# Shared PSUM banks for row maxima and inter-stage pieces in a four-layer attention megakernel

### What does this kernel compute?

```python
x = x + masked_softmax_attention(layernorm(x))     # stage MASKED: key >= query
x = x + picked_linear(layernorm(x))
x = x + rbf_attention(layernorm(x))                # stage RBF: exp(-dist2 * sigma), no softmax
x = x + picked_linear(layernorm(x))
x = x + relative_position_attention(layernorm(x))  # stage REL: softmax, rel_shift of a second term
x = x + linear_plus_pooled(layernorm(x))
x = x + rope_attention(layernorm(x))               # stage ROPE: softmax over rotated q and k
x = x + linear_plus_pooled(layernorm(x))
```

### Which lines change?

`ring` gets a seventh bank and `pm` goes. In rounds that make maxima, units of maxima, the turned row maximum and the pieces take turns, in the order of TensorE's program, on four banks (`ring[0, 1, 2, 6]`); each waits for what stood four places before it in that order, be it maxima (VectorE) or a piece (VectorE or ScalarE). Pieces in the wide rounds of RBF use `ring[6]` alone, and the first units after the wide rounds wait for earlier pieces as well. The plan moves a piece by one tick where its copy would fall on the first or last edge of the wide rounds. In MASKED and ROPE, where ScalarE normalises, its copy of a turned half is issued between its normalising steps when the plan has it earlier than the last of them. The diff, cut to its core (the same replacement of `pm` by the piece's bank is left out at the other copies):

```diff
+WIDE_ENDS = ROUNDS[HEADS].tick, ROUNDS[2 * HEADS - 2].tick
...
+        tick += tick + 1 in WIDE_ENDS
...
+def turns():
+
+    due = {AT[name]: name for name in FILL if 0 <= name[1] < INTERVALS}
+    order = []
+    for rd in ROUNDS.values():
+        for u in range(rd.slots):
+            if u < len(rd.qk):
+                order.append(rd.maxes + u + (0 <= rd.turn < u))
+            if u == rd.turn:
+                order.append(rd.turned())
+            if not rd.wide and rd.tick + u in due:
+                order.append(due[rd.tick + u])
+    return order
+
+
+TURNS = turns()
+PLACE_OF = {who: at for at, who in enumerate(TURNS)}
+SHARED = (0, 1, 2, 6)
+
+
+def fills_to(tick):
+
+    return sum(AT[name] < tick for name in FILL)
...
-        ring = ps("ring", [P, 6, HALF])
+        ring = ps("ring", [P, 7, HALF])
         ppv = ps("ppv", [P, HALF])
-        pm = ps("pm", [P, HALF])
...
-            k = FILL[name] % 7
-            return pm if name[1] >= 0 or k == 0 else ring[:, k - 1]
+            if name[1] < 0:
+                return ring[:, (FILL[name] - 1) % 7]
+            return shared(name) if name in PLACE_OF else ring[:, 6]
+
+        def shared(who):
+
+            return ring[:, SHARED[PLACE_OF[who] % len(SHARED)]]
+
+        def left(who):
+
+            at = PLACE_OF[who] - len(SHARED)
+            if at < 0:
+                return s_pc, FILL["fill", -1, 0, "va", 1] + 1
+            if TURNS[at] in FILL:
+                return s_pc, FILL[TURNS[at]] + 1
+            return s_sm, TURNS[at] + 1
...
                     pe.wait_ge(s_sm, rd.maxes)
                     pe.wait_ge(s_exp, rd.exps)
+                    pe.wait_ge(s_pc, fills_to(rd.tick))
                 elif s == RBF and not rd.wide and ROUNDS[n - 1].wide and u < 3:
                     pe.wait_ge(s_exp, rd.exps)
+                    pe.wait_ge(s_pc, fills_to(rd.tick))
                 elif e >= 3:
                     pe.wait_ge(s_exp, e - 2)
...
-                if item >= 3:
-                    pe.wait_ge(s_sm, item - 2)
-                else:
-                    pe.wait_ge(s_pc, FILL["fill", -1, 0, "va", 1] + 1)
-                if rd.s == RBF and ROUNDS[rd.n - 1].wide and u < 3:
-                    pe.wait_ge(s_exp, rd.exps)
-                bank = ring[:, item % 3]
+                pe.wait_ge(*left(item))
+                bank = shared(item)
...
-                    if i == 0 and item >= 3:
-                        pe.wait_ge(s_sm, item - 2)
+                    if i == 0:
+                        pe.wait_ge(*left(item))
...
                     pe.wait_ge(s_pc, FILL[name])
+                    if name in PLACE_OF:
+                        pe.wait_ge(*left(name))
...
+            def turn_taken(j, i, t, h):
+
+                act.wait_ge(s_pf, FILL["fill", j, i, t, h] + 1)
+                nc.scalar.activation(xnT[:, h * HALF:(h + 1) * HALF], bank_of(("fill", j, i, t, h))[:, :], ACT.Copy).then_inc(s_pc, 1)
+
             def normalise(j, i, w, b, earlier):
                 for t in range(NT):
+                    if t and AT["xn" + w, j, i, t - 1] <= AT["take", j, i, "t" + w, 0] < AT["xn" + w, j, i, t]:
+                        yield AT["take", j, i, "t" + w, 0]
+                        turn_taken(j, i, "t" + w, 0)
                     yield AT["xn" + w, j, i, t]
...
+                    if h == 0 and normalised_by_scalar(j) and AT["take", j, i, t, 0] < AT["xn" + t[1], j, i, NT - 1]:
+                        continue
                     yield AT["take", j, i, t, h]
-                    act.wait_ge(s_pf, FILL["fill", j, i, t, h] + 1)
-                    nc.scalar.activation(xnT[:, h * HALF:(h + 1) * HALF], bank_of(("fill", j, i, t, h))[:, :], ACT.Copy).then_inc(s_pc, 1)
+                    turn_taken(j, i, t, h)
```

More of the change, by code:

```diff
@@ L964, in unit_both @@
                 low, high = slice(0, ROW), slice(ROW, P)
-                scores, tops = bank_kq(rd, u), ring[:, item % 3]
+                scores, tops = bank_kq(rd, u), shared(item)
                 for i in range(max(len(rd.kq[u]), len(rd.qk[u]))):
@@ L998, in turn_max @@
                 item = rd.turned()
-                if item >= 3:
-                    pe.wait_ge(s_sm, item - 2)
-                pe.transpose(ring[:, item % 3].bitcast(BF16)[0:3 * NT, 0:P], mparts[:, (rd.n + 1) % 2].rearrange("p a t -> p (a t)"),
+                pe.wait_ge(*left(item))
+                pe.transpose(shared(item).bitcast(BF16)[0:3 * NT, 0:P], mparts[:, (rd.n + 1) % 2].rearrange("p a t -> p (a t)"),
                              identb[:, :]).then_inc(s_s, 1)
@@ L1087, in starts @@
                                 pe.wait_ge(s_sq, 2 * (i - RBF * B) + g // 2 + 1)
-                            mm = pe.matmul(pm[32 * g:32 * g + 32, :], minus_sigma[:, :],
+                            mm = pe.matmul(bank_of(name)[32 * g:32 * g + 32, :], minus_sigma[:, :],
                                            work[:, g // 2, g % 2 * HALF:(g % 2 + 1) * HALF],
@@ L1097, in starts @@
                         for t in range(NT):
-                            mm = pe.matmul(pm[:, t * H:(t + 1) * H], proj[:, 1, t * P:(t + 1) * P], heads_of[:, :],
+                            mm = pe.matmul(bank_of(name)[:, t * H:(t + 1) * H], proj[:, 1, t * P:(t + 1) * P], heads_of[:, :],
                                            start=True, stop=True)
@@ L1251, in starts @@
                         act.wait_ge(s_pf, FILL["fill", j, i, "nm", 0] + 1)
-                        nc.scalar.activation(norms[:, 0], pm[:, :], ACT.Copy).then_inc(s_pc, 1)
+                        nc.scalar.activation(norms[:, 0], bank_of(("fill", j, i, "nm", 0))[:, :], ACT.Copy).then_inc(s_pc, 1)
                     if s == REL:
@@ L1257, in starts @@
                             nc.scalar.activation(view(H * i)[:, 4 * h:4 * h + 4, :, 0:D],
-                                                 pm[:, :].rearrange("p (t h d) -> p t h d", t=4, h=H), ACT.Copy).then_inc(s_pc, 1)
+                                                 bank_of(("fill", j, i, "va", h))[:, :].rearrange("p (t h d) -> p t h d", t=4, h=H), ACT.Copy).then_inc(s_pc, 1)
             def finishes():
@@ L1378, in copy_max @@
                     dve.wait_ge(s_ldm[prev % SLOTS], places_to(prev))
-                dve.tensor_copy(mrow[:, :], ring[:, rd.turned() % 3].bitcast(BF16)[0:3 * NT, 0:P]).then_inc(s_sm, 1)
+                dve.tensor_copy(mrow[:, :], shared(rd.turned()).bitcast(BF16)[0:3 * NT, 0:P]).then_inc(s_sm, 1)
             def statistics(name, w, count, b, first=0, end=NT + 1):
@@ L1409, in turned_norm @@
                     dve.wait_ge(s_pf, FILL["fill", j, i, t, h] + 1)
-                    dve.tensor_copy(xnT[:, h * HALF:(h + 1) * HALF], pm[:, :]).then_inc(s_pc, 1)
+                    dve.tensor_copy(xnT[:, h * HALF:(h + 1) * HALF], bank_of(("fill", j, i, t, h))[:, :]).then_inc(s_pc, 1)
             def project(j, i, s):
@@ L1419, in project @@
                         dve.wait_ge(s_pf, FILL["fill", j, i, "pr", 2 * n + h] + 1)
+                        bank = bank_of(("fill", j, i, "pr", 2 * n + h))
                         for slot, col in targets:
@@ L1422, in project @@
                             if col is None:
-                                ins = dve.tensor_copy(o, pm[:, :])
+                                ins = dve.tensor_copy(o, bank[:, :])
                             else:
-                                ins = dve.tensor_scalar(o, pm[:, :], cols[:, col:col + 1], None, ALU.add)
+                                ins = dve.tensor_scalar(o, bank[:, :], cols[:, col:col + 1], None, ALU.add)
                         ins.then_inc(s_pc, 1)
@@ L1456, in starts @@
                             dve.tensor_copy(view(H * i)[:, 4 * h:4 * h + 4, :, 0:D],
-                                            pm[:, :].rearrange("p (t h d) -> p t h d", t=4, h=H)).then_inc(s_pc, 1)
+                                            bank_of(("fill", j, i, "va", h))[:, :].rearrange("p (t h d) -> p t h d", t=4, h=H)).then_inc(s_pc, 1)
                     if i == 0:
@@ L1482, in starts @@
                         dve.wait_ge(s_pf, FILL["fill", j, i, "nm", 0] + 1)
-                        dve.tensor_copy(norms[:, 0], pm[:, :]).then_inc(s_pc, 1)
+                        dve.tensor_copy(norms[:, 0], bank_of(("fill", j, i, "nm", 0))[:, :]).then_inc(s_pc, 1)
                     if s == REL:
@@ L1486, in starts @@
                         dve.wait_ge(s_pf, FILL["fill", j, i, "zs", 0] + 1)
-                        dve.tensor_tensor(zsc[:, b], pm[:, 0:NT * H].rearrange("p (t h) -> p t h", t=NT),
+                        dve.tensor_tensor(zsc[:, b], bank_of(("fill", j, i, "zs", 0))[:, 0:NT * H].rearrange("p (t h) -> p t h", t=NT),
                                           zmask[:, :].unsqueeze(2).to_broadcast([P, NT, H]), ALU.add).then_inc(s_pc, 1)
```

### What did one profiled run look like?

One profiled execution on the slowest core, in us unless ns is written; L12 is line 12 of the kernel. 1 busy time (PEld: TensorE's weight loads), 2 busy tenths in 40 slices (PEclk: granted clock), 3 DMA queues, 4 the chain that ended last, 5 costly groups with the idle time before them and its releaser, 6 DMA issues.

```text
span 2801.5 us, 107149 instructions
## 1 busy us (share of the span) xinstructions
PE 2646.5 (94%) x43752; PEld 1571.0 (56%) x43752; DVE 2061.6 (74%) x5518; ACT 2098.5 (75%) x3769; POOL 897.6 (32%) x1605
## 2 busy tenths in 40 slices
PE   5999999999999999999999999999999999999996
PEld 3556565555655545666666666666644444444444
DVE  6888888522222238888788888878889999989993
ACT  3777776899999966666666666656677888878874
POOL 2212324130312503612631361251135235342221
PEclk7999999999999979999999999999999999999998
DMA  3525343343424422312321231222123223223221
GB/s 113 153 83 156 97 115 106 109 121 95 123 87 125 146 83 71 116 50 58 103 85 49 82 116 51 82 80 69 41 64 95 74 71 95 65 78 91 67 72 32
DMA packets 197218, 250.16 MB, mean 89 GB/s; under 512 B 48292, under 2 KB 113124, under 8 KB 196728
## 3 DMA queue, kind: packets, MB, share of 16 engines
q1 hardware_dynamic: 193272, 240.54, 29.0%
q10 hardware_dynamic: 3456, 2.77, 0.4%
HBM read 132.89 MB, written 100.07 MB: 83 GB/s over the span
## 4 chain that ended last, share of the span: by engine, by line
PE 66%; DVE 25%; issue 5%; ACT 2%; DMA 1%; SPq 1%; POOL 0%; ACTq 0%; DVEq 0%; POOLq 0%
PE ppv L1031 27%; DVE mx L1351 18%; PE ring L938 7%; PE ring L888 6%; PE ring L873 5%; PE ring L899 5%; PE pm L1071 2%; DVE seen L1335 2%; PE ring L971 2%; DVE seen L1346 1%; PE pm L1056 1%; PE pm L1135 1%; PE pm L1078 1%; PE pm L1126 1%; PE ring L945 1%
## 5 line engine op out<-in xcount | busy, mean ns | idle before, releaser
L1192 ACT ACTIVATE probs<-ring 128x512 f32<-128x512 f32 (+1 forms) x3280 | 1970.2, 684 | 637.4 <-PE ring L888 317.2
L1351 DVE TENSOR_REDUCE mx<-ring 128x1 f32<-128x512 f32 (+2 forms) x2112 | 1280.4, 649 | 211.0 <-PE ring L938 95.9
L1031 PE MATMUL ppv<-probs,values 128*32 128x128 f32 x30208 | 1114.1, 279 | 7.8 <-POOL probs L1634 3.2
L1031 PEld LDWEIGHTS ppv<-probs,values 128*32 128x32 f32 x30208 | 757.0, 110 | 319.3 <-issue 164.1
L1346 DVE CUSTOM_DVE_ANT_0 seen<-ring,low_seen 128x512 f32<-128x512 f32 x576 | 392.3, 681 | 78.3 <-PE ring L938 78.0
L945 PE MATMUL ring<-kst,qst 48*128 48x512 bf16 (+1 forms) x1060 | 361.6, 390 | 33.9 <-DVE mx L1351 17.7
L899 PE MATMUL ring<-qst,kst 51*128 51x512 bf16 (+2 forms) x1092 | 351.7, 389 | 2.1 <-ACT probs L1192 1.3
L1604 POOL CAST mparts<-mall 128x8 bf16<-128x8 f32 x192 | 36.7, 191 | 807.9 <-DVE mall L1369 544.1
L938 PE MATMUL ring<-kst,qst 112*128 112x512 bf16 (+3 forms) x768 | 253.6, 331 | 12.1 <-DVE mx L1335 7.1
L1634 POOL TENSOR_SCALAR_AFFINE_SELECT probs<-probs 128x512 f32<-128x512 f32 x128 | 81.3, 635 | 564.7 <-ACT probs L1192 351.9
L888 PE MATMUL ring<-qst,kst 115*128 115x512 bf16 (+3 forms) x768 | 250.8, 327 | 0.0
(11 more groups left out here) (170 smaller groups left out, 3010.3 us busy)
## 6 DMA issues: line engine op xcount, KB each, us to landing
qst<-records_q SPq DMA_DIRECT2D x448, 96.0 KB
heads_out<-osb SPq DMA_DIRECT2D x256, 128.0 KB, 2.1
kst<-records_k SPq DMA_DIRECT2D x320, 96.0 KB
records_k<-parts SPq DMA_DIRECT2D x90, 256.0 KB
records_q<-parts SPq DMA_DIRECT2D x90, 256.0 KB
kst<-records_k SPq DMA_DIRECT2D x128, 102.0 KB
oT<-heads_out SPq DMA_DIRECT2D x60, 128.0 KB, 2.7
proj<-proj SPq DMA_DIRECT2D x96, 64.0 KB, 2.0
```

Of the source, the lines that this page charges most:

```text
L1031: mm = pe.matmul(ppv[32 * g:32 * g + 32, c:c + P], values[:, (n // H) % 2, v:v + 32], src[:, at * P:(at + 1) * P], start=u == 0 and qt < 4 ...
L1192: nc.scalar.activation(probs_of(rd.n, u), src, ACT.Exp, scale=1.0 if rd.s == RBF else SCALE).then_inc(s_exp, 1)
L1351: ins = dve.tensor_reduce(mx[:, slot, to:to + 1], bank[:, at * P:(at + nt) * P], AX.X, ALU.max)
```

### How long did it take before?

| | before |
|---|---|
| median time, us | 2794.23 |
| profiled execution: own time / span, us | 2803.82 / 2801.5 |
| TensorE matmul busy, us (share) | 2646.5 (94%) |
| VectorE busy | 2061.6 (74%) |
| ScalarE busy | 2098.5 (75%) |
| GpSimd busy | 897.6 (32%) |
| chain that ended last: TensorE / VectorE / issue | 66% / 25% / 5% |
| of that chain, the reduction of maxima (VectorE, L1351) | 18% |

### What was predicted before the run?

TensorE and VectorE were taken to bound the kernel together, waiting in turn on a short queue. Savings of 15 us (ROPE), 6 (MASKED) and 6 (REL), 27 off 2794.23, gave 2767 us, 8 times in 10 between 2742 and 2798.

### Faster or slower?

Faster: a run takes 2.5% less time than it did.

The changed kernel takes 2727.51 us (median of 4 runs, 2725.29 to 2729.05) against 2794.99 before: a ratio of 0.9746, 95% interval 0.9714 to 0.9779, or 67 us less. The forecast was 27 us. Its profiled execution took 2726.52 us, span 2724.7 us.

What follows compares the result with a forecast made beforehand.

Steps and rivals of the forecast that it cites:

- 6, 6 and 15: Forecast savings in us: MASKED 6, REL 6, ROPE 15, with nothing in RBF; in all 27 us off 2794.23.
- both engines wait in turn on a queue that is too short: In ROPE, VectorE idles 52.7 us behind TensorE's units, TensorE 16.5 + 17.4 us behind maxima; part of the loss is the queue.
- 15 us on VectorE's listed waits in ROPE: ROPE: a quarter to a third of VectorE's 52.7 us of idle time behind TensorE's units would go, 15 us.
- VectorE runs without a gap in ROPE's rounds without pieces: In ROPE's rounds without pieces, the chain of work shows VectorE already without a gap, so nothing can be won.
- little is won in MASKED and REL: Pieces every three ticks take one of four places, maxima keep three, so less is won: 6 us in each stage.
- the size of REL: REL: TensorE's 7.1 us behind the masked maxima and the like unseen under its pipeline, together 6 us saved.
- the strongest way to the other side: Pieces wait for maxima and ScalarE's copies hold their banks: 0.1 us lost on some 170 pieces, without gain 2811 us; slower 0.14.

### Why was the prediction right on the direction and wrong on the size?

**The main cause.** The fourth place in the queue of units from TensorE to VectorE made the kernel faster. The changed kernel took 2727.51 us; with its shared banks and their order kept but each unit waiting three places back, it took 2834.2. Maxima on three banks and pieces on one of their own, with everything else of the change kept, took 2797.71 us, as before (ratio 1.0009, interval 0.9978 to 1.0039). So sharing with three places costs about 37 us and the fourth place pays about 105 (spans of 2792.8, 2830.2 and 2724.7 us). By the traces MASKED became 9.7 us shorter, REL 30.0 and ROPE 23.0; the forecast was 6, 6 and 15, and the time lies below its range of 2742 to 2798 us.

**What the place holds.** The turned row maximum took one of three places once in each round, so that maxima had two there. With three banks kept for maxima and the turned maximum put in the pieces' bank the kernel took 2765.44 us, ratio 0.987 (0.9822 to 0.9918); rounds that hold no piece (those that repeat one time in the kernel before) fell from 6.47 to 5.87 us in MASKED, where four places give 5.83, and from 10.27 to 9.89 us in ROPE, where four give 9.88. In REL they fell from 14.23 to 14.01 and four places give 13.76: the other half is a unit that TensorE couldn't place ahead of the next products with values, and its 0.23 us stall stays in that run. The 38 us between 2765.44 and 2727.51 lie in that half and in the rounds with pieces or other work; they weren't taken apart further.

**Right: direction and, in the main, mechanism.** The prediction said that both engines wait in turn on a queue that is too short, that no work goes away, and that one more unit of lead pays. It didn't name the turned maximum, which takes one of the three places once a round. It also put 15 us on VectorE's listed waits in ROPE; they fell from 52.7 to 37.2 us, and ROPE's rounds outside the repeating ones, where it looked for the gain, became 14 us shorter. Listed waits aren't the stage's time, though: ROPE became 23 us shorter, and 29 against the run with the pieces' own bank, of which one round at a lower clock is some 3.

**Wrong: that VectorE runs without a gap in ROPE's rounds without pieces, so that nothing can be won there.** That was read from a chain of work of which only the longest entries were listed, all runs of VectorE's reductions in these rounds:

```profile
2508.15 5.48 DVE mx L1351 x9
2513.83 2.40 DVE mx L1351 x4
2518.42 5.48 DVE mx L1351 x9
```

From 2516.23 to 2518.42 us nothing is listed. In a round like it, from 2334.91 to 2337.11 us, the chain goes over TensorE: the turned maximum, which has waited 0.30 us for a place, then 32 products with values in two portions, and only then the unit for which VectorE stands idle, the 0.20 us gap behind each turned maximum. In the changed kernel the turned maximum still waits 0.30 us in such a round, but VectorE has one unit more in store and the gap is gone. These rounds fell from 10.27 to 9.88 us, 7 us in 20 of them.

**Wrong: that little is won in MASKED and REL, because pieces that come every three ticks leave the maxima three places.** Pieces stand in a part of the rounds only. Of 61 rounds of REL compared, 39 that hold none gained 0.47 us each, 18 us in all, and 20 of MASKED gained 10. Where pieces do come, the fear was right in MASKED: the 18 rounds that hold pieces by the plan took 166.6 us after 162.1, as sharing with three places cost them 15 us (177.6) and the fourth place gave back 11.

**Wrong: the size of REL, forecast at 6 us from TensorE's listed waits and a little unseen beside them.** REL became 30 us shorter, by far the largest miss. In each round without pieces TensorE lost 0.24 us between the last unit of maxima ahead of the turned maximum and the products with values, and 0.23 us ahead of a later unit. The list counted 7.1 us behind the masked maxima for all of REL, since a stall of 0.24 us behind a matmul that is drawn 0.38 us long shows as 0.05 us of idle time or none. TensorE's busy share, 244.04 of 250 us, misled in the same way: with 133 more matmuls in the same stretch it is 246.25.

The Trainium skill, page Perfetto Trace Analysis, section Identifying Performance Opportunities, states that TensorE's matmul busy share is a poor measure of the distance to the roofline because of pipelining, and that a gap which repeats on an engine that should be full can mean too few buffers. The trace agrees with both: the busy share rose by 1 point (97.6 to 98.5%) where rounds became 3.3% shorter (14.23 to 13.76 us), and the repeated 0.20 us gap of VectorE in ROPE went with one more place.

**Not borne out: the strongest way to the other side.** It was that pieces hold places that maxima need, at 0.1 us for each of some 170 pieces, 17 us. That loss is real and larger, 37 us over the 158 pieces of the shared order when that has three places, but the fourth place outweighs it.

### What carries over to other kernels?

Count who else takes a place in a ring of buffers: one small tenant, here a 24 x 128 transpose, makes a ring of three a ring of two once a round, and a bank that other work left idle most of the time was worth more in the common rotation than on its own, once the rotation was as deep as all its banks together: 2727.51 us, against 2797.71 on its own and 2834.2 in a rotation one place less deep. Measure a queue by the period of a repeated round and compare its issue times row by row; on TensorE the listed waits missed most of a 3% stall. And before a sum says "nothing to win here", add up one whole round of the engine that seems full.

### What did the runs show of the hardware?

The clock fell for longer in one execution and not in others at the same place. Between RBF and REL TensorE pauses for 1.28 us in the trace of before and 1.24 us after. In the profiled execution of before the matmuls that follow soon take 0.60 to 0.61 us for 512 columns, where after they take 0.38 to 0.39. The window from 1000 to 1050 us, before, with the granted clock as the first number behind the engines:

```profile
1000.00:1050.00 50.00, 48.62 (x515) 19.48 (x505) 19.35 (x56) 26.86 (x38) 1.08 (x6) 0.67 0.19 54
```

and after:

```profile
1000.00:1050.00 50.00, 48.08 (x632) 23.39 (x625) 37.93 (x136) 32.72 (x57) 7.92 (x20) 1.00 0.22 62
```

A mean of 0.67 is a stretch at the lower level, 1.2 GHz, among one at 2.4 GHz. With the pieces on a bank of their own again, which takes the same time as before, the clock stayed up, and the stretch from MASKED's last output copy to RBF's took 509.6 us; in the trace of before it took 522.5. So some 10 of the 77 us between the two profiles aren't the change's: the timed medians differ by 67. What decides whether the clock falls there wasn't tried. The spread of the kernel before goes with the clock as well: of 19 timed executions the fastest took 2786.35 us at a mean granted clock of 0.985, the slowest 2821.91 us at 0.970. It also shows in ROPE's rounds outside the repeating ones, which took 6 us longer with the pieces' own bank (485.6 us) than before (479.9): 3.8 us of that is one round, 15.65 us instead of 11.86. There 163 matmuls fill 15.5 us (2678 to 2693.5 us) at a granted clock of 0.67, where before 163 fill 12.0 us (2692 to 2704 us) at 1.00.
